# Edge counts stored two to a byte and unpacked on VectorE, and the adjacency product's chunks in one even run, in a four-layer graph kernel on one core

**Profile.** The page is one execution under the profiler, slowest core; times in us unless marked ns, Lnnn a source line. Parts: engine busy times, 40 slices in busy tenths (PEclk is TensorE's granted clock), DMA queues, the critical chain, the costliest instruction groups (busy, mean ns, idle before and its releaser), DMA issues. The chain is left out here.

```text
span 15879.6 us, 392042 instructions
## 1 busy us (share of the span) xinstructions
PE 13338.8 (84%) x139592; PEld 8678.4 (55%) x139593; DVE 8833.2 (56%) x13201; ACT 5096.5 (32%) x10549; POOL 7479.4 (47%) x8530
## 2 busy tenths in 40 slices
PE   2888888888867989899998898788888888888887
PEld 2777777777734555555555555444444444444444
DVE  7777777777732111111111101288888888888888
ACT  2555555555510000000000000144444444444444
POOL 4777777777700000000000000177777777777776
PEclk8999999999967999999999999899999999999999
DMA  3222222222205888899888898611111111111111
GB/s 90 58 58 57 57 58 59 57 58 58 58 16 226 336 331 326 327 338 342 330 335 323 329 340 306 219 30 31 32 31 31 31 31 31 31 31 31 31 31 29
DMA packets 1140464, 2192.20 MB, mean 138 GB/s; under 512 B 399083, under 2 KB 506087, under 8 KB 1138759
## 3 DMA queue, kind: packets, MB, share of 16 engines
q1 hardware_dynamic: 928851, 2062.78, 36.3%
q0 software_dynamic: 210496, 113.01, 5.4%
HBM read 2002.85 MB, written 172.28 MB: 137 GB/s over the span
## 5 line engine op out<-in xcount | busy, mean ns | idle before, releaser
L1408 POOL DMA_INDIRECT m_src<-x_after_layer,m_idx x3240 | 3108.2, 959 | 6903.1 <-DMA m_idx<-in_src 5787.3
L1166 PE MATMUL p_prod<-a_slot,f_parts 128*32 128x448 fp8e4 x90552 | 4476.0, 360 | 512.7 <-issue 464.9
L1166 PEld LDWEIGHTS p_prod<-a_slot,f_parts 128*32 128x32 bf16 x90552 | 2546.2, 99 | 2389.5 <-issue 700.7
L175 POOL DMA_INDIRECT l_xin<-in_x,l_idx x3240 | 3068.6, 947 | 1167.3 <-issue 969.9
L1539 PE MATMUL radial_ps<-radial_w,radial_hidden 128*128 128x384 f32 x6480 | 2458.1, 511 | 401.3 <-DVE m_products L1678 210.0
L1544 PE MATMUL m_visit_ps<-m_products,m_onehot 128*128 128x288 f32 x8420 | 2357.9, 428 | 451.8 <-DVE m_products L1697 237.1
L1259 DVE TENSOR_TENSOR agg<-agg,p_back 128x224 f32 x154 | 59.7, 388 | 4581.6 <-PE p_back L1180 4581.6
L1544 PEld LDWEIGHTS m_visit_ps<-m_products,m_onehot 128*128 128x128 f32 x8420 | 1604.9, 194 | 1225.3 <-issue 636.2
L1539 PEld LDWEIGHTS radial_ps<-radial_w,radial_hidden 128*128 128x128 f32 x6480 | 1139.1, 191 | 1629.6 <-DVE m_products L1678 759.3
L745 DVE TENSOR_TENSOR hot_hi<-window_hi,number_ps 128x1568 bf16<-128x1568 f32 x784 | 1401.2, 1787 | 870.5 <-PE degree_ps L577 714.7
L1219 ACT COPY turned<-p_prod 128x896 f32<-128x896 f32 x154 | 139.5, 906 | 5122.7 <-PEq L1173 5122.7
(11 more groups left out here) (197 smaller groups left out, 10902.5 us busy)
## 6 DMA issues: line engine op xcount, KB each, us to landing
a_slot<-multiplicity_digit SPq DMA_DIRECT2D x1078, 1568.0 KB, 9.5
multiplicity_digit<-a_image SPq DMA_DIRECT2D x392, 392.0 KB
edge_w<-in_edge_weight SPq DMA_DIRECT2D x324, 320.0 KB
l_xin<-in_x,l_idx POOLq DMA_INDIRECT x3240
m_src<-x_after_layer,m_idx POOLq DMA_INDIRECT x3240
xt<-in_edge_attr SPq DMA_DIRECT2D x324, 80.0 KB
edge_directions<-rel_unit SPq DMA_DIRECT2D x12, 675.0 KB, 3.8
m_unit<-edge_directions SPq DMA_DIRECT2D x324, 25.0 KB
```

Of the source, the lines that this page charges most:

```text
L175: pool.indirect_dma_start(k.xin[m][:, j, :], None, k.io["x"], bass.IndirectOffsetOnAxis(k.idx[m][:, j:j + 1], 0)).then_inc(k.gathered[m], 16)
L1166: mm = nc.tensor.matmul(view(prod[m][rows, w, :], 0, [[QW, 2], [1, QW]]), source[:, h * HH + j, r * D:(r + 1) * D], slots[h][:, 2 * w:2 * ...
L1408: pool.indirect_dma_start(src[m][:, j, :], None, k.x3_d, bass.IndirectOffsetOnAxis(idx[m][:, j:j + 1], 0)).then_inc(gathered[m], 16)
```

**Starting point.**

| | us |
|---|---|
| median of 3 runs | 20059.03 (20038.53 to 20081.51) |
| span of the profiled execution | 15879.6 |
| preparing | 0 to 385 |
| building the image, edge net | 385 to 4690 |
| node net of layer 0 | to about 4880 |
| product stage | 4880 to 10210 |
| tensor messages | 10210 to 15879.6 |

**Computes.**

```python
# layer 0: a net over edges, averaged at the target node
h = relu(concat([x[row], edge_attr]) @ w1a + b1a) @ w1b + b1b
agg = segment_sum(h, col) / maximum(count, 1)
out0 = relu(concat([x, agg]) @ w2a + b2a) @ w2b + b2b
# layer 1: ten steps of propagation
f = feat
for _ in range(10):
    f = f * src_norm                                  # out_deg ** -0.5
    f = segment_sum(f[src], dst) * dst_norm           # in_deg ** -0.5
    f = 0.9 * f + 0.1 * feat
# layer 2: one more segment_sum(x[src], dst)
# layer 3: tensor messages from an edge's length and direction, summed at dst
```

**Patch.** The planes hold two counts in a byte: of each group of 14 source blocks, the first seven in the low half and the last seven in the high half. A slot in device memory is then 4 x 1568 bytes a partition. ACT writes the raw number 0 to 15 as a byte, by scaling the count with 2^-9, which is fp8's smallest step (the fp8 code of k x 2^-9 is the byte k). After the fold VectorE packs a whole quarter by one operation, shift and or, into a new tile `packed`, and SP stores from there, all parts in the groups m = 3 to 5. `packed` is single: VectorE waits for the store of the quarter before, and ACT waits for the packing (`image_packed`) in place of the store.

In the product stage SP loads into two packed buffers, as VectorE frees them (`a_unpacked`). VectorE unpacks a slot by two int32 operations, mask, and shift and mask, once the slot is loaded and PE has given the slot buffer back (`a_used`). PE waits for `a_unpacked`. ACT multiplies by 2^9 times 16 to the digit when it copies the product, and `select` is a plain identity.

PE's drain goes: ACT waits for the last slot's `a_used`. Every chunk is turned back behind the first slot of the next one (`TURN_AFTER = 1`), across the ends of the passes too; only the first chunk of the last pass does it ahead of its product (0), since its parts depend on that block, and one turning back stands at the very end. At a pass's start two chunks are written out ahead of the loop over the other six pairs. VectorE's program for a chunk is: unpack the next chunk's seven slots, add the turned block, finish it.

The parts of the diff on which the work turns (the repair stage, which does not run here, packs its digits too):

```diff
-PLANE = NQ * P * NB * QW
+HJ = HH // 2
+PW_H = HJ * QW
+PACKED = HG * PW_H
+PLANE = NQ * P * PACKED
+RAW_SCALE = 2.0 ** -9
+NIBBLES = 0x0F0F0F0F
+STORES = ((), (), (), (0, 1), (2, 3, 4), (5, 6))
...
 (SP, building the image)
-            def store(q, part, first=False):
+            def store(q, part):
                 if part == 0:
-                    await_alone(sp, k.passed_sp, a_taken, q * QP + (QP + 2))
-                    if not first:
-                        await_alone(sp, k.passed_sp, image_stored, q * (16 * HG))
+                    await_alone(sp, k.passed_sp, image_packed, q + 1)
...
-                    store(u + 1, m)
-                    if m == NX - 1:
-                        store(u + 1, HG - 1)
+                    for part in STORES[m]:
+                        store(u + 1, part)
...
 (ACT, building the image)
-                    nc.scalar.copy(view(image[:], h * (NB * QW) + 4 * l, [[QW, NB], [1, 4]]).bitcast(FP8),
-                                   view(a_ps[:], l % 2 * 512, [[1, NB], [NB, 4]]), saturate=False).then_inc(a_taken, 1)
+                    nc.scalar.activation(view(image[:], h * (NB * QW) + 4 * l, [[QW, NB], [1, 4]]).bitcast(FP8),
+                                         view(a_ps[:], l % 2 * 512, [[1, NB], [NB, 4]]), ACT.Copy, scale=RAW_SCALE, saturate=False).then_inc(a_taken, 1)
...
-                    await_alone(act, k.passed_act, image_stored, u * (2 * 16 * HG) + (h + 1) * 16 * HG)
-                    act.wait_ge(folds_done, u * 2 + (h + 1))
+                    await_alone(act, k.passed_act, image_packed, u * 2 + (h + 1))
...
 (VectorE, building the image)
-            def fold(q):
-                dve.wait_ge(folds_done, q + 1)
+            def fold(q, n, first=False):
+                await_alone(dve, k.passed_dve, folds_done, q + 1)
                 nc.vector.tensor_reduce(worst[:, bass.ds(q, 1)], check_ps[:, 0:2 * QW], AX.X, ALU.max).then_inc(folds_read, 1)
+                if not first:
+                    await_alone(dve, k.passed_dve, image_stored, q * (16 * HG))
+                words = image[:].bitcast(I32)
+                half = lambda j: view(words, n * (NB * QW // 4) + j * (PW_H // 4), [[HH * QW // 4, HG], [1, PW_H // 4]])
+                stt(view(packed[:], 0, [[PW_H // 4, HG], [1, PW_H // 4]]), half(1), 4, half(0),
+                    ALU.logical_shift_left, ALU.bitwise_or).then_inc(image_packed, 1)
...
 (SP, product stage)
+                def load(plane, chunk, n, j):
+                    await_alone(sp, k.passed_sp, a_unpacked, n * SLOTS + (j + 1))
+                    sp.dma_start(view(packed[j % 2][:], 0, [[PW_H, 4], [1, PW_H]]),
+                                 slot_part(plane, chunk, j % HG)).then_inc(a_loaded[j], 16)
...
 (PE, product stage)
+                def turn_back(n, m):
+                    pe.wait_ge(product_copied, n * 2 + (m + 2))
+                    pe.wait_ge(taken, n * 2 + (m + 1))
+                    was = 1 - m
+                    for j in range(CB):
+                        mm = nc.tensor.matmul(back[was][:, j * D:(j + 1) * D], turned[:, was, j * P:(j + 1) * P], select[:],
+                                              start=True, stop=True)
+                    mm.then_inc(summed, 1)
...
-                        await_alone(pe, k.passed_pe, a_loaded[h], n * 32 + 16 * (m + 1))
+                        await_alone(pe, k.passed_pe, a_unpacked, n * SLOTS + (HG * m + h + 3))
...
                         mm.then_inc(a_used, 1)
-
-                    pe.drain().then_inc(product_ready, 1)
+                        if h + 1 == turn_after:
+                            turn_back(n, m)
+                def one_pass(p, source, turn_after=TURN_AFTER):
+                    with pe.Fori(0, planes):
+                        n = pe.snap(u, min_val=0, max_val=passes * DIGITS * NCH)
+                        product(n, 0, source, p, turn_after)
+                        product(n, 1, source)
+                        pe.reg_add(u, u, 1)
+                        with pe.Fori(1, NCH // 2):
                             n = pe.snap(u, min_val=0, max_val=passes * DIGITS * NCH)
+                            for m in range(2):
+                                product(n, m, source)
                             pe.reg_add(u, u, 1)
...
 (ACT, product stage)
-                        act.wait_ge(product_ready, n * 2 + (m + 1))
-                        act.wait_ge(summed, n * 2 + (m + 1))
-                        nc.scalar.copy(view(turned[:], m * CW, [[HW, 2], [1, HW]]),
-                                       view(prod[m][:], 0, [[512, 2], [1, HW]])).then_inc(product_copied, 1)
+                        await_alone(act, k.passed_act, a_used, n * SLOTS + (HG * m + 2 * HG))
+                        await_alone(act, k.passed_act, summed, n * 2 + (m + 1))
+                        nc.scalar.activation(view(turned[:], m * CW, [[HW, 2], [1, HW]]), view(prod[m][:], 0, [[512, 2], [1, HW]]),
+                                             ACT.Copy, scale=weight[:, bass.ds(d, 1)]).then_inc(product_copied, 1)
...
 (VectorE, product stage)
+                def unpack(n, j, ahead=0):
+                    await_alone(dve, k.passed_dve, a_loaded[j], n * 16 + (16 + 16 * ahead))
+                    await_alone(dve, k.passed_dve, a_used, n * SLOTS + (SLOTS * ahead + j + 1))
+                    words = PW_H // 4
+                    frm = view(packed[j % 2][:].bitcast(I32), 0, [[words, 4], [1, words]])
+                    half = lambda i: view(slots[j % HG][:].bitcast(I32), i * words, [[2 * words, 4], [1, words]])
+                    ts(half(0), frm, NIBBLES, None, ALU.bitwise_and)
+                    ts(half(1), frm, 4, NIBBLES, ALU.logical_shift_right, ALU.bitwise_and).then_inc(a_unpacked, 1)
...
                             for m in range(2):
-                                dve.wait_ge(summed, n * 2 + (m + 3))
-                                part = view(agg[:], c2 * (2 * CB * D) + m * CB * D, [[1, CB * D]])
-                                tt(part, part, back[m][:], ALU.add).then_inc(taken, 1)
+                                for h in range(HG):
+                                    unpack(n, (1 - m) * HG + h, m)
+                                add(n, m, c2)
+                                if finish is not None:
+                                    with dve.If(planes - d == 1):
+                                        finish(c2 * 2 + m)
+                                        if finish is not into_x and m == 1:
+                                            dve.drain().then_inc(parts_ready, 1)
```

112 lines of the change are left out of this document (55 added, 57 removed).

**Forecast.** PE's own program, not the loads, was taken to bound the product stage. Product stage -123 us and edge stage +49 us made -74: span 15805.6 plus 4179.4 us outside it gave 19985 us, range 19850 to 20200.

**Outcome.** The edit saved 0.64% of the run time.

The changed kernel takes 19930.5 us (median of 4 runs, 19921.1 to 19936.7) where before, in the same comparison, takes 20067.0 (median of 4): a ratio of 0.9936, with a 95% interval of 0.9920 to 0.9951. That is 128 us less by the ratio, 98 to 161 by its interval. The forecast was 19985 us and 74 us less.

What follows compares the result with a forecast made beforehand.

Steps and rivals of the forecast that it cites:

- The bound: Product stage: PE's own program sets the pace and the loads follow it, so halving the bytes buys nothing by itself.
- Turning back: Product stage: without the drain, PE's idle ahead of turning a chunk back goes, 0.35 us a chunk, 50 us won.
- Restarts: Product stage: each start over of PE's loop over chunks costs 8.8 us extra, 1.2 us less than before; 60 us won.
- Pass ends: Product stage: two chunks no longer turned back in a row at pass borders; 18 us won (0 to 35).
- Unpacking: Product stage: VectorE's two operations a slot, 1.03 us each, stay hidden beside PE; 5 us lost ahead of the first pass.
- Packing and the activation: Edge stage: packing loses 49 us, ACT's dropped store wait wins 15, its scaled activation loses 15; 49 us longer in sum.
- the two kinds of quarters: Edge stage: 36 quarters have VectorE slack that absorbs the packing; 18 have none and lose 2.7 us each.
- The 4179 us: Whole kernel: 4179.4 us of the timed median lie outside the profiled span, unexplained, and are carried over unchanged.
- The rival that put the difference down to the declared planes: Outside the span: time there belongs to the five declared planes and half goes, giving 17895 us; chance 0.10.
- Loads as the bound: Product stage: loads of 6.6 us or more make VectorE's round the bound; 21310 us at 9.5 us a load; chance 0.07.
- Packing late in every quarter: Edge stage: a packing operation over 3.8 us is late in all 54 quarters, +146 us, some 20190 us; chance 0.10.
- No difference: Both stages: PE still spends the booked idle, product stage -20 us, edge stage +30 us, 20069 us; chance 0.11.

Runs made afterwards that it cites:

- second profile of before: The kernel before, profiled again with no edit: 19827.1 us, span 19825.3 us.

**Why the prediction was right, and where not.**

**The bound.** Right. PE's own program set the product stage: the DMA share fell from 0.88 to 0.55 and the gain stands at the drain, the starts over and the pass ends. That half the bytes bought nothing by themselves follows from the waits; no run changes PE's order with the bytes left whole. With the pairs written out the bytes may count: 7 x 1568 KB a chunk in 29.59 us would be 380 GB/s, and before had 330 GB/s at a share of 0.88, some 375 at a full one (an estimate).

**Turning back.** Mechanism right, size a little small: 0.51 us a chunk where 0.35 was taken from between 0 and 0.6; 143 x 0.51 = 73 us and not 50. The drain put back costs 0.56 us a chunk, so the truth lay near the upper end and nothing is seen to be spent on the change between kinds of matmul. The price that I did not give is the one for the other place: 1.49 us a chunk ahead of the slot.

**Restarts.** Right in size, and by luck. 39.71 - 30.06 = 9.65 us before and 38.11 - 29.55 = 8.56 after: 55 x 1.09 = 60 us. In the ten passes for which 50 x 1.2 was taken it is 9.90 and 8.82, so 54 us, and the last pass, for which nothing was, gave the other 5. But 8.8 us was a point between two ends, and no row before could give it. The same loop behind other code cost 5.4 us (bf16 visits), below the lower end of 7.2, and 7.1 (most degree matmuls left out); four runs with the changed kernel's PE program gave 8.1 to 8.6. So the price goes with the code ahead; what PE waits for at a start over was not shown. That the 1.09 us are the code's place alone is not shown either, since the loads' bytes were halved too; a 16 KB instruction packet took 1.06 us on average before and 1.04 after, so the lighter traffic is hardly seen in it.

**Pass ends.** Too small. The ten borders stood 401.8 us apart in all before and 363.7 after; less ten undisturbed copies each (300.6 and 295.5) that is 101.2 and 68.2, so 33 us and not 18. The five where the code runs straight on gave 19 of it, as forecast; the step that was too small is the other five, put at nothing. They gained 14: the four where the outer loop starts over stand 38.5 to 39.1 us before and 35.1 to 35.4 after, which the upper end (35) allowed.

**Unpacking.** Right in each step: 976 and 970 ns an operation (1.03 us taken), 4.5 us a load (4.5 taken), 2532 / 154 = 16.4 us of VectorE a chunk (18 taken), hidden with time to spare, and still so where PE's chunks come every 29.59 us. The 83.9 us of PE's waits that bear the unpacking's name are starts over, as shown above. From the end of the last visit to the first product it is 495.2 us before and 500.7 after: the 5 us forecast ahead of the first pass. The double rate for short runs did not show. That the DMA share would fall to "about half" was off: 0.55.

Product stage: 73 + 60 + 33 = 166, and 5 more for 0.51 us at each of the ten borders, are the 171 us from first copy to last (5230.9 to 5060.2). With the 5 us lost ahead that is -166 where -123 was forecast.

**Packing and the activation.** The sum was near, the way to it was not. The image stage, first to last visit, is 7413.8 to 7432.6 us with the change's image code and 7372.7 with that of before on the same chip: 41 to 60 us, where +49 was forecast. That is one run of before against three. But the packing showed 17 us for one operation, within the spread of 19, and 29 for a second; the two kinds of quarters on which the 49 us rested belong to an execution in which no handover is late. That the sum came near is luck. The activation is 496 ns against 488, 8 x 3136 = 25 us of ACT, of which a third was booked on the path; how much of the rest is its own was not measured. ACT's wait for the image's store is gone; it was 15.7 us in the second profile of before, where 15 were taken. In the one run of the changed kernel without late handovers (the gathers left out) the image stage is 4203.5 us against 4168.0 in the first profile of before: +35, though those two differ in the gathers too, and there the quarters are from 3.1 us shorter to 5.0 longer, 0.5 on average, with no third of them seen to stand out by 2.7.

**The 4179 us.** Wrong, and by the prediction's own sign, a changed time outside the span. They were carried over as time outside the span, when a span of 0.79 of the median should have been read as another kind of execution. Outside the span lie 1.8 us; inside it are late handovers of PE in the two stages where GpSimd gathers (3.0 ms of late time in the image stage). The forecast survived by luck: it was worked out in an execution unlike the timed ones, and most of the change lies in the product stage, which has no gathers and is the same in both kinds, 5260.6 and 5267.4 us. The whole closes only roughly: 166 us won and 41 to 60 lost leave 106 to 125 of the measured 128 (98 to 161), and the message stage, which nothing here touches, took from 6281 to 6489 us over the runs of the changed kernel and its variants. The rival that put the difference down to the declared planes falls with it: they were halved and nothing of the kind moved.

**The rivals.** Loads as the bound: a load lands in 4.5 us, far from the 6.6 at which it would begin. Every load is one DMA of 784 KB in runs of 1568 bytes, and halving the runs cost 0.04 of DMA share (0.55 to 0.59) and at most 5.7 us of the product stage (5091.7 to 5097.4). Packing late in every quarter: the operation is 3.0 us, under the 3.8, and even two of them made 46 us. No difference: the idle that I booked was won, and more.

**What to carry to other kernels.**

Hold the profile's span against the timed median before anything else: here they differ by 1.8 us wherever the profile was of an execution like the timed ones, and by 4179 where it was not, and then only stages that look the same in both can be argued from. A serial step between two products is better put behind the first piece of the next one than ahead of it, since the other engine's copy is hidden there (no idle of PE behind the slot, 1.42 us ahead of it; 0.5 us a chunk won against 1.0 lost for these two places). PE's loop paid for each start over here, 5.4 to 9.7 us with other code around it, so before polishing such a loop's body, try it written out: 466 us of a 5.1 ms stage against 171 for the whole change.

**What the runs showed of the hardware.**

With GpSimd's indirect gathers beside it PE hands over late. In every profiled execution with gathers but the first of before, twelve of them, 970 to 1098 of the 3136 handovers in the image stage are over 1 us late, up to 11.8 us in the changed kernel and 18.7 in the run with most degree matmuls left out, and 93 to 96% of the late time lies in a burst of ten gathers (12.2 us), moved back by 2.2 us as above. Inside a late stretch two handovers with nothing but the same 784 columns between them stand up to 5.3 us apart in the changed kernel (327 of 570 over 1 us, median of these 2.9), outside it 1.3 at the most (median 0.65). Without gathers none of 3136 is late. In the message stage, which gathers too, 269 of the 1119 recorded releases of the radial matmuls come over 1 us behind their recorded end in the changed kernel, where the first profile of before has 1 of 1607. The granted clock does not show it directly: its records know 1.0 and 0.5, and in 236 of 281 stretches a fall to 0.5 comes near the start or some us into it. Outside the stretches two such handovers stand 0.39 us apart at a granted clock of 1.0 and 0.65 where it is at 0.5 (medians), so half clock alone is far from the 2.9 and 5.3 inside. Still, 4.8 of the 7.5 ms of the changed kernel's image stage run at 0.5, against 0.6 of 4.1 ms without the gathers; how the 3.4 ms between them divide into late handovers and half clock was not measured. Neither the f32 visits nor most of the degree matmuls are needed for it (316 stretches and 2938 us without them). How the gathers come to make PE late, and why one execution of the kernel before ran with the same 3240 gathers and no late handover at all, is not settled; no run here repeated that execution.
